# Scaled scatter with addition for the last experts, and reordered embedding loads, in a four-stage transformer kernel on one Trainium2 core

## The chip, the cores and the metric

The kernel runs on one core of one Trainium2 chip. The core has a matrix engine (PE, with its weight loads shown as PEld), a vector engine (DVE), an activation engine (ACT), a general engine (POOL), and a queue engine (SP) that only issues transfers; ACT and POOL issue transfers as well (shown as ACTq, POOLq, and for SP as SPq). 16 DMA engines carry the transfers. The metric is the device time of one execution in microseconds (us); the median of several runs counts.

## The reference, cut to what matters

Images are cut into patches and embedded, then four residual stages follow. The last one, which the change touches most, is a mixture of experts with two of eight experts for each token.

```python
h = _L0_tok_ref(x, ...)                                   # tokens @ W + b, cls token, positions
h = h + _L0_attn_ref(_layernorm(h, axis=-1), ...)         # causal attention, 16 heads
h = h + _L0_ffn_ref(_layernorm(h, axis=-1), ...)          # 8 experts, best one
h = h + _L1_attn_ref(_layernorm(h, axis=-1), ...)         # Mamba-2 block, GLU
h = h + _L1_ffn_ref(_layernorm(h, axis=-1), ...)          # 8 experts, best two

def _L1_ffn_ref(x, rw1, rb1, rw2, rb2, we1, be1, we2, be2):
    logits = jax.nn.silu(xt @ rw1 + rb1) @ rw2 + rb2
    _, idx = jax.lax.top_k(logits, K)                     # K = 2
    w = jax.nn.softmax(jnp.where(mask, logits, -jnp.inf), axis=1)
    h = jax.nn.silu(jnp.einsum('nd,edh->enh', xt, we1) + be1[:, None, :])
    eo = jnp.einsum('enh,ehd->end', h, we2) + be2[:, None, :]
    y = xt + jnp.einsum('ne,end->nd', w, eo)
```

There are 64 images of 37 tokens, 256 numbers each; an expert has 1024 hidden units. All is float32.

## The kernel before, in words

The 2368 tokens stand as 22 tiles of 111 rows (three images; the last tile is padded), in one SBUF tensor `h` of 128 x 22 x 256. Each stage is a block of five instruction streams, one for each engine, written by hand; they meet at semaphores. `run` (L44) lays out a loop over the tiles with a lag for each step, so an engine's order is the order of that list. At the end of a block `clear` (L93) frees the semaphores and makes all engines wait for each other: the next block starts when the last of them arrives, SP included.

`embed` (L358) is the first block. SP loads the embedding matrix `wT`, the tables `base` and `pos`, the identity, and then the patches of one tile after the other into four buffers (`load`, L389). PE waits for the four tables (L396), then for each tile multiplies six chunks (L402) and three tiles later turns the normalised tile round (`turn`, L291). ACT copies the turned tile out (`keep`, L300). Between these copies ACT issues loads: the four attention matrices one by one, and at tile 8 the 22 small tables of `weights` and `small` (L437 to L439, issued at L173).

`route_top2` (L869) opens the last expert stage. For each tile DVE normalises (L281, into four buffers `xn`), adds the result to `h` (L906), and SP writes the normalised tile to a DRAM table `x_rows` (L895). DVE may reuse a buffer of `xn` when that write has landed (L912). PE, ACT and DVE then work out the router's logits, and DVE a chain of small instructions that ends with the two scores of each token (L932), one number for each token in a 111 x 22 tile.

`Sparse.place` (L1564) sorts the tokens by expert, and for each of 44 blocks of 128 slots writes down which token stands in a slot (`source`) and to which row of a DRAM table `y_rows` its result goes (`target`). Each pair of token and choice has its own row; empty slots go to spare rows.

`Sparse.experts` (L1699) works through the blocks two at a time in different buffers. POOL gathers a block's rows (L1777) and four blocks later scatters its results (L1786). SP loads the weights of an expert when it changes. PE turns the rows (L1865), multiplies up (L1878) and down in three products of split numbers (L1891). DVE splits (L1944, L1949) and adds the output bias (`keep_y`, L1938). When all results are in DRAM, SP reads both rows of every token back into `yg` (L1841), DVE and POOL scale them by the scores and add them to `h` (L1962; L1792, L1797), and SP writes `h` out (L1851, L1853). The first expert stage uses the same class with one choice; its results are read back and added likewise.

A transfer that writes or reads a tile has as many rows as the tile: 111 in `x_rows`. The loads of `yg` and the stores of `out` are cut into 96 and 15 partitions (`CUTS`, L26).

## Time and profile before

| | us |
|---|---|
| median of 3 runs | 1621.91 (1621.36 to 1624.66) |
| the profiled execution, its own time | 1627.26 |
| its span, first to last instruction | 1625.5 |
| embedding, to the first attention instruction | 0 to 92 |
| router of the last stage | 1189 to 1232 |
| placing | 1233 to 1267 |
| the 44 blocks of experts | 1268 to 1587 |
| reading back, summing, writing out | 1587 to 1625.5 |

A row of the timeline says when a group of like instructions began, how long from its first to its last, the engine and line, what it writes and reads, and in brackets how long the engine was idle before and what ended that. A transfer's row on SPq, ACTq or POOL is the issue alone, not the transfer. A row of the windows gives, for a stretch, each engine's busy time, the granted PE clock as a share of full speed, the mean busy share of the 16 DMA engines, and what they moved in GB/s.

### The profile page before, as it was taken

To read this page: it belongs to the slowest core of one execution; us is meant where nothing else is said; L and a number is where in the kernel's file an instruction comes from. 1 tells how busy PE (TensorE), PEld (TensorE's weight loads), DVE (VectorE), ACT (ScalarE), POOL (GpSimd) and SP (SyncE) were. 2 spreads that over 40 slices of the span, in tenths; PEclk is the share of its full clock that TensorE was granted. 3 is DMA by queue.
4 is the path that set the end of the run, shared out by engine and by line. 5 is a ranking of instruction groups with operands and counts; after the bars stand their busy time and mean duration, and the time that the engine had idled before them with its cause. 6 is when DMAs were issued, how large, how long until landed. Compare 5 with 4: busy or idle time off the path is not lost. (4 is left out here: it accounts for less than half of the span.)

```text
span 1625.5 us, 31292 instructions
## 1 busy us (share of the span) xinstructions
PE 1333.5 (82%) x10198; PEld 1182.4 (73%) x10198; DVE 945.2 (58%) x1516; ACT 790.5 (49%) x1558; POOL 450.4 (28%) x507
## 2 busy tenths in 40 slices
PE   7789999999995469998347888988863699999990
PEld 5578888888874469998335656666562599999990
DVE  3535566666574735555664667767557355555555
ACT  0224444444441148776354444444331477777770
POOL 1310000000003212221344657666420122222214
PEclk9889999999995579999568999989986699999995
DMA  7300000000002153432300000000010512241227
GB/s 238 102 1 2 1 1 1 1 0 0 0 1 75 42 195 133 158 94 81 83 0 1 1 0 1 1 1 1 1 47 16 188 37 94 93 148 38 90 88 183
DMA packets 44627, 91.01 MB, mean 56 GB/s; under 512 B 10748, under 2 KB 31001, under 8 KB 39944
## 3 DMA queue, kind: packets, MB, share of 16 engines
q1 hardware_dynamic: 32656, 66.46, 12.8%
q0 software_dynamic: 6720, 18.36, 3.6%
q10 hardware_dynamic: 5176, 5.24, 1.0%
q8 instruction: 42, 0.69, 0.2%
q14 instruction: 33, 0.27, 0.1%
HBM read 189.51 MB, written 16.60 MB: 127 GB/s over the span
## 5 line engine op out<-in xcount | busy, mean ns | idle before, releaser
L1878 PE MATMUL ffn_ps<-ffn_xbT,ffn_w 128*128 128x128 f32 x2240 | 266.6, 278 | 1.1 <-DMA ffn_bias<-in_b 1.1
L1878 PEld LDWEIGHTS ffn_ps<-ffn_xbT,ffn_w 128*128 128x128 f32 x2240 | 260.7, 195 | 1.5 <-issue 1.5
L1914 ACT ACTIVATE ffn_hid<-ffn_ps,ffn_bias 128x128 f32<-128x128 f32 x560 | 159.8, 369 | 90.9 <-PE ffn_ps L1878 90.9
L1944 DVE TENSOR_TENSOR ffn_hid_low<-ffn_hid,ffn_hid_high 128x1024 fp32r<-128x1024 f32 x70 | 85.8, 1225 | 202.8 <-ACT ffn_hid_high L1920 202.8
L1949 DVE TENSOR_TENSOR ffn_w_low<-ffn_w,ffn_w_high 128x2048 fp32r<-128x2048 f32 x70 | 160.5, 2293 | 38.3 <-ACT ffn_w_high L1926 38.3
L1891 PE MATMUL ffn_ps<-ffn_w_high,ffn_hid_high 128*128 128x256 f32 x560 | 166.6, 297 | 12.7 <-issue 6.7
L1786 POOL DMA_INDIRECT ffn_y_rows<-ffn_yb,ffn_target x70 | 69.3, 990 | 340.2 <-DVE ffn_yb L1938 340.2
L1891 PE MATMUL ffn_ps<-ffn_w_low,ffn_hid_high 128*128 128x256 f32 x560 | 159.9, 286 | 0.0
L1891 PE MATMUL ffn_ps<-ffn_w_high,ffn_hid_low 128*128 128x256 f32 x560 | 159.9, 285 | 0.0
L1926 ACT ACTIVATE ffn_w_high<-ffn_w 128x2048 fp32r<-128x2048 f32 x70 | 133.1, 1901 | 0.2 <-DMA ffn_w<-in_W 0.2
L1891 PEld LDWEIGHTS ffn_ps<-ffn_w_high,ffn_hid_high 128*128 128x128 f32 x560 | 108.9, 194 | 18.7 <-issue 18.7
L1891 PEld LDWEIGHTS ffn_ps<-ffn_w_low,ffn_hid_high 128*128 128x128 f32 x560 | 109.2, 195 | 0.0
L1891 PEld LDWEIGHTS ffn_ps<-ffn_w_high,ffn_hid_low 128*128 128x128 f32 x560 | 108.9, 194 | 0.0
L1777 POOL DMA_INDIRECT ffn_xb<-ffn_x_rows,ffn_source x70 | 68.3, 976 | 144.0 <-POOLq L96 103.0
L687 DVE TENSOR_REDUCE top<-psS 111x8 f32<-111x888 f32 x44 | 47.6, 1083 | 76.0 <-PE psS L580 76.0
L515 POOL CAST xh<-xT 128x444 fp32r (+1 forms) x11 | 6.1, 554 | 306.6 <-PE psP L538 304.3
L651 ACT ACTIVATE pT<-psT 111x444 f32<-111x444 f32 x88 | 47.5, 540 | 85.1 <-PE psT L591 84.8
L640 ACT ACTIVATE qk<-psP 128x444 f32<-128x444 f32 x88 | 47.7, 542 | 62.1 <-PE psP L538 60.9
L1920 ACT ACTIVATE ffn_hid_high<-ffn_hid 128x1024 fp32r<-128x1024 f32 x70 | 74.1, 1059 | 2.2
L402 PE MATMUL psE<-tok_wT,patches 128*111 128x256 f32 x264 | 63.9, 396 | 12.8 <-DMA patches<-in_patchesT 11.5
L291 PE MATMUL ln_psT<-ident,ln_xn 111*128 111x111 f32 x132 | 30.8, 326 | 50.0 <-DVE ln_xn L281 40.5
L1472 DVE SCALAR_TENSOR_TENSOR m_xbc<-m_raw,conv_w,m_xbc 128x444 f32<-128x444 f32 (+1 forms) x108 | 65.2, 675 | 5.5 <-ACT m_xbc L1385 5.5
(259 smaller groups left out, 3383.6 us busy)
## 6 DMA issues: line engine op xcount, KB each, us to landing
ffn_w<-in_W SPq DMA_DIRECT2D x140, 1024.0 KB
ffn_bias<-in_b SPq DMA_DIRECT2D x70, 128.0 KB
patches<-in_patchesT SPq DMA_DIRECT2D x22, 333.0 KB
ffn_yg<-ffn_y_rows SPq DMA_DIRECT2D x21, 288.0 KB, 5.3
ffn_x_rows<-xr SPq DMA_DIRECT2D x22, 111.0 KB
ffn_x_rows<-ln_xn SPq DMA_DIRECT2D x22, 111.0 KB
out<-h SPq DMA_DIRECT2D x7, 288.0 KB
ffn_xb<-ffn_x_rows,ffn_source POOLq DMA_INDIRECT x70, 2.9
```

The source lines that it names most:

```text
L402: mm = nc.tensor.matmul(psE[0:TT, k % 2, 0:D], patches[:, k, kc, :], wT[:, kc, :], start=kc == 0, stop=kc == KP - 1)
L640: nc.scalar.activation(qk[:, (k // 2) % 2, 2 * n:2 * n + 2, :], psP[:, n % 2, 0:4 * TT].rearrange("p (c t) -> p c t", c=2), ACT.Copy).then ...
L1472: nc.vector.scalar_tensor_tensor(out=dst, in0=raw[:, ch, 0:images, tap:tap + TOK], scalar=conv_w[:, ch, tap:tap + 1], in1=dst, op0=ALU.mul ...
L1777: pool.indirect_dma_start(xb[:, b % 2, j, :], None, self.x_rows, bass.IndirectOffsetOnAxis(ap=self.source[:, at:at + 1], axis=0))\
L1786: pool.indirect_dma_start(self.y_rows, bass.IndirectOffsetOnAxis(ap=self.target[:, at:at + 1], axis=0), yb[:, d % 2, j, :], None).then_inc ...
L1878: mm = nc.tensor.matmul(ps1[:, (s * NU + u) % 4, q * BLOCK:(q + 1) * BLOCK], w1[:, s, kc, f * 128:(f + 1) * 128], xbT[:, s, kc, :], start= ...
L1891: mm = nc.tensor.matmul(ps2[:, (s * SUB + j) % 2, 0:D], x[:, s, f, j * 128:(j + 1) * 128], w[:, s, f, :], start=f + m == 0, stop=f == KF - ...
L1914: ins = nc.scalar.activation(hid[:, f, :], ps1[:, (s * NU + u) % 4, q * BLOCK:(q + 1) * BLOCK], ACT.Silu, bias=bias1[:, s, f:f + 1])
L1920: nc.scalar.activation(hidh[:, s, :, :], hid[:, :, :], ACT.Copy).then_inc(hid_high, 1)
L1926: nc.scalar.activation(w2h[:, s, :, :], w2[:, s, :, :], ACT.Copy).then_inc(w2_high, 1)
L1944: nc.vector.tensor_tensor(hidl[:, k % 2, :, :], hid[:, :, :], hidh[:, k % 2, :, :].bitcast(F32), ALU.subtract).then_inc(hid_low, 1)
L1949: nc.vector.tensor_tensor(w2l[:, k % 2, :, :], w2[:, k % 2, :, :], w2h[:, k % 2, :, :].bitcast(F32), ALU.subtract).then_inc(w2_low, 1)
```

## The change

In the last stage a result is scaled by its score before it leaves the core, and the DMA adds it to a row of `y_rows` that already holds `h`. For that the router stores `h` and the scores in DRAM, POOL gathers a score for each slot beside each block's rows, DVE multiplies (one instruction more for each block), and POOL's scatter adds; each scatter waits for the one before to land, the first for the stores of `h`. Reading back, summing and the stores of `h` go; one DRAM-to-DRAM copy of `y_rows` to `out` takes their place. In the embedding, tile 0's patches are loaded ahead of the matrix, which comes in three parts with a semaphore each; PE waits for each part and no longer for the tables; and the 22 small loads move from ACT at tile 8 to SP behind the last patches. The core of the diff:

```diff
@@ embed, sync
-            sp.dma_start(wT[:, :, :], a["tok_WT"].rearrange("(c p) d -> p c d", p=128)).then_inc(loaded, 16)
-            sp.dma_start(base[0:TT, :], a["cls_or_b"]).then_inc(loaded, 16)
-            sp.dma_start(pos[0:TT, :], a["pos"]).then_inc(loaded, 16)
-            sp.dma_start(ident[:, :], a["ident"]).then_inc(loaded, 16)
+            rows = a["tok_WT"].rearrange("(c p) d -> p c d", p=128)
 
             def load(i, k):
                 reused(sp, embedded, i, NP)
                 sp.dma_start(patches[:, k, :, :], a["patchesT"][:, i, :, :]).then_inc(patches_in[k], 16)
+                if isinstance(i, int) and i == 0:
+                    for j in range(WPARTS):
+                        at = slice(j * span, (j + 1) * span)
+                        sp.dma_start(wT[:, at, :], rows[:, at, :]).then_inc(wT_in[j], 16)
+                    sp.dma_start(base[0:TT, :], a["cls_or_b"]).then_inc(loaded, 16)
+                    sp.dma_start(pos[0:TT, :], a["pos"]).then_inc(loaded, 16)
+                    sp.dma_start(ident[:, :], a["ident"]).then_inc(loaded, 16)
             run(sp, NT, NP, [(0, load)])
+            weights.issue(sp)
+            small.issue(sp)
@@ embed, tensor
-            pe.wait_ge(loaded, 64)
+                    if isinstance(i, int) and i == 0 and kc % span == 0:
+                        pe.wait_ge(wT_in[kc // span], 16)
@@ embed, scalar
-                if isinstance(i, int) and i == 2 * len(Split.NAMES):
-                    weights.issue(act)
-                    small.issue(act)
@@ route_top2, sync
-            run(sp, NT, U, [(0, store_x)])
+            def store_h(i, k):
+                sp.wait_ge(h_done, i + 1)
+                through(sp, i, g["passed"])
+                sp.dma_start(ffn.sums_of(i), h[0:TT, i, :]).then_inc(ffn.h_rows_in, 16)
+            run(sp, NT, U, [(0, store_x), (1, store_h)])
             for k in range(U):
                 sp.wait_ge(x_stored[k], 16 * len(range(k, NT, U)))
+            sp.wait_ge(scores_done, 1)
+            for j in range(2):
+                sp.dma_start(ffn.score_rows[j * NTOK:(j + 1) * NTOK, :].rearrange("(i p) o -> p (i o)", p=TT),
+                             ffn.scores[j][0:TT, :], allow_slow_non_contiguous=True)\
+                    .then_inc(ffn.score_rows_in, 16)
@@ Sparse.place, vector
+                if C == 2:
+                    link(nc.vector.tensor_scalar(second[:], token[:], 0.0, None, ALU.max))
+                    link(nc.vector.tensor_copy(self.score_source[:], second[:]))
...
@@ Sparse.experts, gpsimd
+                        if self.adding:
+                            if b == 0:
+                                pool.wait_ge(self.score_rows_in, 32)
+                            pool.indirect_dma_start(
+                                self.slot_score[:, b:b + 1], None, self.score_rows,
+                                bass.IndirectOffsetOnAxis(ap=self.score_source[:, b:b + 1], axis=0))\
+                                .then_inc(score_in[b % 2], 16)
+                    if b >= 4 and self.adding:
+                        d = b - 4
+                        pool.wait_ge(y_scaled, d + 1)
+                        if d == 0:
+                            pool.wait_ge(self.h_rows_in, 16 * NT)
+                        else:
+                            pool.wait_ge(stored[(d - 1) % 2], ((d - 1) // 2 + 1) * 16)
+                        pool.indirect_dma_start(
+                            self.y_rows, bass.IndirectOffsetOnAxis(ap=self.target[:, d:d + 1], axis=0),
+                            yb[:, d % 2, 0, :], None, compute_op=ALU.add).then_inc(stored[d % 2], 16)
@@ Sparse.experts, sync (behind the last scatter)
+                if self.adding:
+                    flat = out.rearrange("b t d -> (b t) d")
+                    sp.dma_start(flat, self.y_rows[0:IMAGES * TOK, :]).then_inc(h_stored, 16)
+                    sp.wait_ge(h_stored, 16)
+                    return
@@ Sparse.experts, vector, keep_y
+                    if self.adding:
+                        dve.wait_ge(score_in[s], since(b, k, 16))
+                        dve.wait_ge(kept2, b + 1)
+                        nc.vector.tensor_scalar(yb[:, s, 0, :], yb[:, s, 0, :], self.slot_score[:, at], None,
+                                                ALU.mult).then_inc(y_scaled, 1)
```

SP's own order at the start of the program, before:

```order
L384 DMA tok_wT<-in_tok_WT 128x6x256
L385 DMA base<-in_cls_or_b 111x256
L386 DMA pos<-in_pos 111x256
L387 DMA ident<-in_ident 128x128
L391 DMA patches<-in_patchesT 128x666 x6
```

and now:

```order
L391 DMA patches<-in_patchesT 128x666
L395 DMA tok_wT<-in_tok_WT 128x2x256 x3
L396 DMA base<-in_cls_or_b 111x256
L397 DMA pos<-in_pos 111x256
L398 DMA ident<-in_ident 128x128
L391 DMA patches<-in_patchesT 128x666 x5
```

The patches of tile 0 moved ahead of everything; those of tile 1 still stand behind all tables.

SP's order in the router of the last stage (`route_top2`), before, from its first six tiles through its loop (L895 is the store of a normalised tile, L62 the loop's start) to the block's end:

```order
L895 DMA ffn_x_rows<-ln_xn 111x256 x6
L62 UNCONDITIONAL_BRANCH
L62 ISA
L895 ISA
L895 DMA ffn_x_rows<-ln_xn 111x256
...
L895 DMA ffn_x_rows<-ln_xn 111x256
L62 REGISTER_ALU
L62 COMPARE_AND_BRANCH
L869 UNCONDITIONAL_BRANCH
```

and now, in the first tiles and at the block's end:

```order
L906 DMA ffn_x_rows<-ln_xn 111x256 x2
L911 DMA ffn_y_rows<-h 111x256
L906 DMA ffn_x_rows<-ln_xn 111x256
L911 DMA ffn_y_rows<-h 111x256
...
L911 DMA ffn_y_rows<-h 111x256
L917 DMA ffn_score_rows<-ffn_score 111x22x1 x2
```

Between two stores of `x_rows` there is now a store of the same size, and two element-wise stores stand between the last tile and the block's end.

POOL's order at the start of the last experts, before:

```order
L1777 DMA ffn_xb<-ffn_x_rows,ffn_source 128x256 x5
L1786 DMA ffn_y_rows<-ffn_yb,ffn_target 10516x256
L1777 DMA ffn_xb<-ffn_x_rows,ffn_source 128x256
L1786 DMA ffn_y_rows<-ffn_yb,ffn_target 10516x256
L1777 DMA ffn_xb<-ffn_x_rows,ffn_source 128x256
```

and now, at its first blocks and where the scatters begin:

```order
L1814 DMA ffn_xb<-ffn_x_rows,ffn_source 128x256
L1821 DMA ffn_slot_score<-ffn_score_rows,ffn_score_source 128x1
L1814 DMA ffn_xb<-ffn_x_rows,ffn_source 128x256
L1821 DMA ffn_slot_score<-ffn_score_rows,ffn_score_source 128x1
...
L1821 DMA ffn_slot_score<-ffn_score_rows,ffn_score_source 128x1
L1833 DMA ffn_y_rows<-ffn_yb,ffn_target 8074x256
L1814 DMA ffn_xb<-ffn_x_rows,ffn_source 128x256
```

The second gather of rows now stands behind a gather of scores.

## Rows read from the trace of the kernel before

**Rows 1.** Windows of five stretches; columns as told above, in parentheses the instructions.

```profile
1300.00:1430.00 130.00, 130.00 (x1114) 128.42 (x1113) 73.89 (x59) 104.22 (x211) 37.34 (x38) 1.00 0.22 73
...
1207.00:1223.00 16.00, 15.94 (x150) 15.74 (x149) 9.56 (x32) 9.26 (x32) 0.00 (x0) 1.00 0.20 72
...
1606.00:1619.00 13.00, 0.00 (x0) 0.00 (x0) 11.63 (x18) 0.00 (x0) 8.18 (x11) 0.50 1.00 271
...
51.00:51.50 0.50, 0.00 (x0) 0.00 (x0) 0.00 (x0) 0.00 (x0) 0.00 (x0) 0.50 0.28 15
51.50:52.00 0.50, 0.00 (x0) 0.00 (x0) 0.00 (x0) 0.00 (x0) 0.00 (x0) 0.50 0.18 10
```

**Rows 2.** Timeline of the tail, behind the last product.

```profile
1586.74 0.42 DVE L1938 TENSOR_TENSOR ffn_yb<-ffn_ps,ffn_bias 128x256 f32<-128x256 f32 x1 [4.41 <-PE ffn_ps L1891]
1587.44 0.97 POOL L1786 DMA_INDIRECT ffn_y_rows<-ffn_yb,ffn_target  x1 [3.86 <-DVE ffn_yb L1938]
1589.92 14.10 SPq L1841 DMA_DIRECT2D ffn_yg<-ffn_y_rows  x28
...
1618.33 0.33 SPq L1853 DMA_DIRECT2D out<-h  x1
```

**Rows 3.** Waits of SP's queue: total us, times, longest us.

```profile
SPq L898 <- DMA ffn_x_rows<-ln_xn: 5.2, 2, 4.7
...
SPq L1710 <- DMA out<-h: 4.6, 1, 4.6
```

**Rows 4.** Timeline of the embedding: first product, tiles 1, 11 and 12, the stall.

```profile
11.54 12.36 PE L402 MATMUL psE<-tok_wT,patches 128*111 128x256 f32 x48 [11.54 <-DMA patches<-in_patchesT]
...
38.05 0.52 ACTq L173 DMA_DIRECT2D bo<-in_bo  x1
...
39.94 1.75 ACTq L173 DMA_DIRECT2D less_e<-in_number_less_e  x1
...
46.21 0.42 DVE L419 TENSOR_TENSOR h<-psE,base 111x256 f32<-111x256 f32 x1 [1.34 <-PE psE L402]
...
55.14 0.60 ACT L300 ACTIVATE xT<-ln_psT 128x222 f32<-128x222 f32 x2 [16.74 <-issue]
...
60.51 0.42 DVE L419 TENSOR_TENSOR h<-psE,base 111x256 f32<-111x256 f32 x1 [12.86 <-PE psE L402]
...
63.30 0.42 DVE L419 TENSOR_TENSOR h<-psE,base 111x256 f32<-111x256 f32 x1 [1.34 <-PE psE L402]
```

**Rows 5.** Timeline: SP's last patches, and the embedding's last copy.

```profile
60.65 14.68 SPq L391 DMA_DIRECT2D patches<-in_patchesT  x6
...
90.83 0.36 ACT L300 ACTIVATE xT<-ln_psT 128x222 f32<-128x222 f32 x1 [0.98 <-PE ln_psT L291]
```

**Rows 6.** Timeline of the last router: two normalised tiles, and its last instruction.

```profile
1207.05 0.41 DVE L281 TENSOR_SCALAR ln_xn<-h,ln_mv,ln_rstd 111x256 f32 x1 [0.53 <-issue]
...
1221.16 0.41 DVE L281 TENSOR_SCALAR ln_xn<-h,ln_mv,ln_rstd 111x256 f32 x1 [0.58 <-DMA ffn_x_rows<-ln_xn]
...
1232.26 0.18 DVE L932 TENSOR_TENSOR ffn_score<-r_top,ffn_score 111x22 f32<-111x22 f32 x1
```

**Rows 7.** SP's stores of normalised tiles: duration ns min/median/max, first and last start us.

```profile
L895 SPq DMA_DIRECT2D ffn_x_rows<-ln_xn x22: 245/246/263, 1191.3 to 1223.1; - x22
```

**Rows 8.** Timeline of the experts' start.

```profile
1268.33 1.08 POOL L1777 DMA_INDIRECT ffn_xb<-ffn_x_rows,ffn_source  x1 [73.98 <-POOLq L96]
...
1269.72 0.97 POOL L1777 DMA_INDIRECT ffn_xb<-ffn_x_rows,ffn_source  x1 [0.30 <-issue]
...
1275.52 0.69 PE L1865 MATMUL ffn_psX<-ident,ffn_xb 128*128 128x128 f32 x2 [1.13 <-DMA ffn_xb<-ffn_x_rows,ffn_source]
```

**Rows 9.** One block of the experts: DVE idle, POOL's scatter; all scatters' landing.

```profile
1557.88 1.23 DVE L1944 TENSOR_TENSOR ffn_hid_low<-ffn_hid,ffn_hid_high 128x1024 fp32r<-128x1024 f32 x1 [2.46 <-ACT ffn_hid_high L1920]
...
DMA to landing us min/median/max: 2.4/2.4/4.1
```

**Rows 10.** DMA issues: KB each, median us from issue to landing.

```profile
Wq_raw<-in_Wq ACTq DMA_DIRECT2D x1, 1024.0 KB, 6.1
```

More of the change, by code:

```diff
@@ L374, in embed @@
         patches_in = [sem(f"patches_in{s}", c) for s in range(NP)]
+        WPARTS = 3
+        wT_in = [sem(f"wT_in{j}", c) for j in range(WPARTS)]
+        span = KP // WPARTS
         mhalf_set = sem("mhalf_set", c)
@@ L404, in project, with turn @@
                 mm.then_inc(embedded, 1)
-            run(pe, NT, NP, [(0, project), (3, lambda i, k: ln.turn(pe, i, k))])
+            def turn(i, k):
+                if isinstance(i, int) and i == 0:
+                    pe.wait_ge(loaded, 48)
+                ln.turn(pe, i, k)
+            run(pe, NT, NP, [(0, project), (3, turn)])
         @block.vector
@@ L1691, in _ @@
                 link(nc.vector.tensor_copy(self.target[:], empty[:]))
-                if C == 2:
-                    link(nc.vector.tensor_scalar(second[:], token[:], float(NTOK), None, ALU.is_ge))
-                    link(nc.vector.scalar_tensor_tensor(out=token[:], in0=second[:], scalar=-float(NTOK),
-                                                        in1=token[:], op0=ALU.mult, op1=ALU.add))
                 link(nc.vector.tensor_scalar(token[:], token[:], 0.0, None, ALU.max))
@@ L1736, in experts @@
             kept2 = sem(n + "kept2", c)
+            score_in = [sem(f"{n}score_in{j}", c) for j in range(2)]
+            y_scaled = sem(n + "y_scaled", c)
             stored = [sem(f"{n}stored{j}", c) for j in range(2)]
@@ L1797, in add @@
                     nc.gpsimd.tensor_tensor(h[0:p, i, :], h[0:p, i, :], y, ALU.add).then_inc(added_pool, 1)
-                for _ in sum_tiles(pool, shares[1], add):
-                    pass
+                if not self.adding:
+                    for _ in sum_tiles(pool, shares[1], add):
+                        pass
             @block.sync
@@ L1951, in _ @@
                 run(dve, NB, 2, [(1, rest_of_hid), (1, rest_of_w2), (2, keep_y)])
+                if self.adding:
+                    return
                 taken = 0
@@ L1965, in _ @@
                 for i in sum_tiles(dve, shares[0], add):
-                    if out is None:
-                        statistics(i)
-                        taken = i
-                if out is None:
-                    statistics(NT)
+                    statistics(i)
+                    taken = i
+                statistics(NT)
 def host_arrays(v):
```

49 lines of the change are left out of this document (26 added, 23 removed).

## The prediction, made before the changed kernel ran

> **What bounds the kernel now.** I read four views in this order: the windows by stage, the timeline of the tail, the timeline of the embedding, and the timeline and waits of the last router. The reader is to see in them that each stage has its own limit, so each edit is priced in its own stage.
>
> In the 44 blocks of experts PE is the bound: it is busy for all of 130 us at full clock, DVE for 74, POOL for 37, and the DMA engines for 0.22 [rows 1]. The tail has no product in it: the bias add of the last block starts at 1586.74, its scatter is issued at 1587.44, SP goes on at 1589.92, the read-back alone takes 14.1 us to issue, and the last store to `out` is issued at 1618.33 [rows 2]; the engines move 271 GB/s at a share of 1.00 [rows 1]. The embedding has a stall: ACT issues its small loads from 38.05 to 55.14 and is late with its copies by 16.74; tile 12's add comes at 60.51, 14.30 after tile 11's, where the next tile takes 2.79 [rows 4]. The last router runs at the pace of its own stores: nine tiles from 1207.05 to 1221.16 are 1.57 us each, DVE waits for a store in most of them [rows 6], and the DMA share is a flat 0.20 at 72 GB/s [rows 1]. 0.20 of 16 engines is 3.2: a 111-row tile keeps about three engines busy, and 113.7 KB in 1.57 us is those 72 GB/s. These three have no room; the other thirteen idle.
>
> **The embedding.** The stall goes: 14.30 - 2.79 = 11.5 us. The earlier patches let PE begin tile 0 sooner, but tile 1's patches still stand behind all tables on SP's queue. They land where tile 0's did (11.54), plus their own 341 KB at 271 GB/s, 1.3 us; tile 1 started a tile later (12.36 us for four, 3.1 each) [rows 1, 4]. Gain 3.1 - 1.3 = 1.8, between 0 and 3.1. Against it, SP now issues the 22 small loads behind the last patches. That issue ends at 75.33 [rows 5], now at 62.0; the loads took 17.1 on ACT [rows 4], so SP is free at 79.1, while the last copy ends at 91.19 - 13.3 = 77.9 [rows 5]. The block's end waits for SP: 1.2 lost (0 to 3). The embedding gives 11.5 + 1.8 - 1.2 = 12.1. The tables that attention wants are first of the 22, so nothing there is late.
>
> **The router of the last stage.** A store of `h` of the same 111 rows now goes between every two stores of `x_rows`. Since the three engines are full, each adds its 1.57. Tile 21 is normalised when tile 17's store has landed, with 16 stores of `h` ahead of it: 25.1 later, so DVE's chain, which ended at 1232.44 [rows 6], ends at 1257.5. SP waits for the last `x_rows` store. It landed at 1223.35 + 5.2 = 1228.6 [rows 3, 7]; now 20 stores of `h` are ahead: + 31.4, 1260.0. SP is the later one: 27.6 lost (0 if `h` found free engines, 29 at most with the last two stores).
>
> Then SP issues the two score stores. Each writes 111 x 22 = 2442 single numbers, one run of four bytes each because the table's order is transposed. With the same 111 rows on three engines that is 814 runs for each engine, 1628 for both. Issuing is not free when work is outstanding: a store issue takes 0.25 us [rows 7], but the fifth small load on ACT, behind four that put some 127 rows on the same engines (bo, mask and rms_w of 111 rows, 37 for each engine, gate 16), took 1.75 [rows 4]. I read this as a queue that holds some 130 rows for an engine and then holds the issuer. So SP is held while the last two `h` stores (3.1) and about 1500 runs are worked off, and the block's end, and placing behind it, with SP. The price of a run is not in this trace. From below: loads of 32-byte rows, 0.28 of 16 engines for 0.5 us at 15 GB/s (234 rows), are 9.6 ns a row; the next window (0.18, 10 GB/s, 156 rows) gives 9.2, with 2.9 engines busy [rows 1]. From above: a 1 KB row of these stores, 1.57 us / 37 = 42 ns. A run of four bytes is nearer to the 32-byte row: 1500 x 9.6 = 14.4. Together 0.5 + 3.1 + 14.4 = 18.0, between 0.5 (SP not held, the stores lie beside placing's 34 us) and 66.6.
>
> The Trainium skill, "DMA: Bandwidth & Descriptors", section Specifications, says that a transfer below 512 bytes is read, modified and written. By that a four-byte store would cost more than the 32-byte loads that I took; no row here shows such a store.
>
> **Placing and the experts.** Two small DVE instructions more, 0.2 each as the like one of 0.18 [rows 6]: 0.4. POOL's second gather of rows now waits behind a gather of scores: 1.4, the distance of two gathers now (1268.33 to 1269.72), and PE's first product waits for that second gather [rows 8]: 1.4 lost. In the blocks the scaling takes about 0.42, as the bias add does [rows 2], and falls into the 2.46 that DVE idles before its split [rows 9]; without that cover it would be 44 x 0.42 = 18. POOL gets three issues of 1.0 where it had two, in the 7.1 us of a block (1275.52 to 1586.74 over 44 [rows 2, 8]; 37 of 130 busy now [rows 1]), and its gathers run about two blocks ahead. The scatter waits for the one before: its landing took 2.4, at most 4.1 [rows 9], an adding one perhaps twice that, and has 7.1. Behind it only the gathers queue, with their lead. I count nothing.
>
> **The tail.** Now it is 1625.5 - 1587.16 = 38.3 from the end of the last bias add. After the change: the wait and scaling 0.46; POOL's start 0.28 [rows 2]; the adding scatter 4.1 (the longest landing [rows 9]; 2.4 to 8); the copy of 2368 KB. For the copy, 1 MB landed 6.1 after issue [rows 10], and the other 1344 KB at 271 GB/s [rows 1] are 5.1: 11.2, between 8 and 18 (that, if reading and writing DRAM share those 271). Then the end: SP waited 4.6 behind the last issue (1618.66) [rows 2, 3], to 1623.3; 2.2 remain. Sum 18.2 with SP's turn; gain 20.1 (12 to 25).
>
> **Sum.** -12.1 + 27.6 + 18.0 + 0.4 + 1.4 - 20.1 = +15.2 us. The profiled execution took 1627.26 of its own, 1.8 around its span; it would take 1642.5. It lies 5.35 above the median of the runs shown, 1621.91, so the median becomes 1637.
>
> **Rivals.** Small writes at double price: the read-modify-write as a mechanism of this kernel, each run twice a 32-byte row, 19.2 ns; 1500 runs 28.8, so 1651. For it: these runs are written to DRAM, and the short rows that I priced are read from it. Against it: two windows of short rows agree on 9.2 and 9.6 [rows 1], so their handling, not their bytes, is what is paid. The rule is that of the Trainium skill named above.
>
> Full price of a row: if a run costs a row's 42 ns whatever its size, the score stores take 66.6 and the time is 1685. The 9.2 to 9.6 ns of loads speak against it.
>
> SP is not held: the score stores are queued at once and land beside placing. Then 17.5 less: 1619.5. The issue of 1.75 speaks against it, but that was one load behind quite other sizes.
>
> The `h` stores are hidden (the other side): the 1.57 of a tile is PE's and not the stores', as PE is busy 15.94 of 16.00 in that window [rows 1], and the engines would carry twice as much. Then 27.6 less: 1609.5, faster. Its place is the router's 22 tiles, and it decides from the point where two stores fit into 1.57 us. Against it: DVE, not PE, is waited for, and it waits for the store [rows 6].
>
> That the change doesn't do what it says: the stall could only move, with SP's 22 loads holding the block's end for all their 17 us; that would cost 11 of the 12.1 gained and end near 1648, inside the range.
>
> **How the numbers follow.** Forecast 0.46, double price 0.16, full price 0.13, SP not held 0.15, `h` hidden 0.10. From no change this kernel can be told at about 0.2% (3.2 us: 1618.7 to 1625.1). The forecast and both price rivals lie above it but for 0.03 of the forecast (+3.2 at a small copy and an early start): slower 0.72. SP not held sits at 1619.5, within by 0.09 and faster by 0.06; with `h` hidden, faster is 0.16 and the same 0.12. The range 1613 to 1680 leaves out `h` hidden and most of the full price, under 0.2. The forecast's own range is 1626 to 1648.
>
> **What would show it.** Right: tiles of the last router at 3.1 us, with DVE waiting for the store and a DMA share still near 0.20; SP's second score issue lasting some 10 us or more and placing starting near 1267 (1233.5 - 12.1 + 45.6); no gap at tile 12; last bias add to the end about 18. Wrong: router tiles at 1.6; two score issues of under 1 us; PE idle in the blocks, or a scatter's landing above 7.1; a copy above 18.

## The result, and the profile after

The changed kernel is slower by 0.39%: 1631.39 us against 1624.75 for the kernel before (medians of 17 runs each on one chip), ratio 1.0039, 95% interval 1.0024 to 1.0054. The forecast was 1637.0, in the range of 1613 to 1680; it stood on a kernel before of 1621.91, 2.8 less than the median here. The profiled execution took 1634.41 us with a span of 1632.5, which is 7.0 more than the span before.

The timeline of the changed kernel, in five places: the embedding, the last router's end, the start of placing, a late change of weights, and the tail.

```profile
4.78 5.02 PE L411 MATMUL psE<-tok_wT,patches 128*111 128x256 f32 x12 [4.78 <-DMA tok_wT<-in_tok_WT]
11.62 8.02 PE L411 MATMUL psE<-tok_wT,patches 128*111 128x256 f32 x36 [1.82 <-DMA patches<-in_patchesT]
...
72.68 0.90 SPq L173 DMA_DIRECT2D lanes<-in_lanes  x2
...
76.00 0.55 POOL L525 CAST xh<-xT 128x444 fp32r<-128x444 f32 x1 [2.12 <-SPq L468]
...
1224.43 0.41 DVE L281 TENSOR_SCALAR ln_xn<-h,ln_mv,ln_rstd 111x256 f32 x1 [2.14 <-DMA ffn_x_rows<-ln_xn]
1227.39 0.41 DVE L281 TENSOR_SCALAR ln_xn<-h,ln_mv,ln_rstd 111x256 f32<-111x256 f32 x1 [2.01 <-DMA ffn_x_rows<-ln_xn]
...
1240.07 0.18 DVE L953 TENSOR_TENSOR ffn_score<-r_top,ffn_score 111x22 f32<-111x22 f32 x1
1240.41 9.53 SPq L917 DMA_DIRECT2D ffn_score_rows<-ffn_score  x2
1251.01 0.22 DVE L1666 CAST ffn_ones<-ones 111x111 bf16<-111x111 f32 x1 [10.75 <-PEq L96]
...
1561.27 5.46 PE L1927 MATMUL ffn_ps<-ffn_xbT,ffn_w 128*128 128x128 f32 x32 [2.24 <-DMA ffn_bias<-in_b]
1561.97 0.41 DVE L1987 TENSOR_TENSOR ffn_yb<-ffn_ps,ffn_bias 128x256 f32<-128x256 f32 x1
1573.05 0.42 DVE L1987 TENSOR_TENSOR ffn_yb<-ffn_ps,ffn_bias 128x256 f32<-128x256 f32 x1
...
1616.70 0.42 DVE L1987 TENSOR_TENSOR ffn_yb<-ffn_ps,ffn_bias 128x256 f32<-128x256 f32 x1 [4.89 <-PE ffn_ps L1940]
...
1617.87 1.55 POOL L1833 DMA_INDIRECT ffn_y_rows<-ffn_yb,ffn_target  x1 [4.23 <-DVE ffn_yb L1993]
1621.74 0.68 SPq L1895 DMA_DIRECT2D out<-ffn_y_rows  x1
```

The reader is to see five things. PE begins its first product at 4.78 instead of 11.54 [rows 4], and SP's last small load is issued by 73.6, before the embedding ends. The last two tiles of the router are 2.96 apart, others 3.16, where the kernel before had 1.57 [rows 6]. SP's two score stores hold the queue for 9.53, and placing starts 10.8 after the router's last instruction. PE waits 2.24 for a bias behind new weights, and from one bias add to the next (1561.97 to 1573.05) it took 11.08, where most blocks have 6.66 to 6.90. The span ends 10.8 behind the issue of the output copy.

Windows of the changed kernel: the router's, the last of its stores and the score stores', the one behind them, and the experts' (start and end, length, busy time and count of PE, PEld, DVE, ACT and POOL, PE clock, DMA share, GB/s).

```profile
1207.00:1223.00 16.00, 14.82 (x73) 14.36 (x73) 4.57 (x15) 4.86 (x16) 0.00 (x0) 0.50 0.20 72
...
1241.00:1242.00 1.00, 0.00 (x0) 0.00 (x0) 0.00 (x0) 0.00 (x0) 0.00 (x0) 0.50 0.20 73
...
1242.50:1243.00 0.50, 0.00 (x0) 0.00 (x0) 0.00 (x0) 0.00 (x0) 0.00 (x0) 0.50 0.27 10
...
1243.00:1259.00 16.00, 2.69 (x24) 2.60 (x24) 4.63 (x17) 0.00 (x0) 0.00 (x0) 0.50 0.35 2
1260.00:1261.00 1.00, 0.00 (x0) 0.00 (x0) 0.93 (x3) 0.00 (x0) 0.00 (x0) 0.50 0.07 0
...
1300.00:1430.00 130.00, 126.67 (x1074) 125.25 (x1074) 77.30 (x72) 103.72 (x210) 94.43 (x52) 0.99 0.37 90
```

The queues of 1243 to 1259 (packets, MB, share of 16 engines):

```profile
q1 hardware_dynamic: 4316, 0.02, 35.1%
```

The DMA share adds up what all packets took. 0.351 of 16 engines for 16 us, over 4316 packets, is 20.8 ns each, and 5.6 of them were under way at a time.

In the router the DMA share is still 0.20 at 72 GB/s, exactly as before [rows 1], with half as many tiles: the same three engines are full. The granted clock fell to half speed there (0.50, 1.2 GHz), behind a PE that waited in every tile. In the experts the DMA share rose from 0.22 to 0.37 and POOL's busy time from 37 to 94 us of 130 [rows 1].

Where the 7.0 us are, by landmarks of the timelines, for all kernels of this study. The columns are in us: first attention instruction; first normalise of the last router; from there to the first gather of the experts (router, gap and placing); from that to the end of the last bias add; from there to the span's end; the span.

| | attention at | router at | to first gather | experts | tail | span |
|---|---|---|---|---|---|---|
| before | 91.97 | 1190.85 | 77.5 | 318.8 | 38.3 | 1625.5 |
| after | 76.00 | 1170.89 | 115.4 | 330.8 | 15.4 | 1632.5 |
| embedding part alone | 76.34 | 1178.40 | 77.4 | 317.8 | 39.0 | 1612.7 |
| scatter part alone | 92.46 | 1188.26 | 115.3 | 330.2 | 16.0 | 1649.7 |
| `h` stores cut | 78.03 | 1169.67 | 102.0 | 329.5 | 15.6 | 1616.7 |
| score stores cut | 75.72 | 1174.27 | 114.4 | 328.3 | 15.3 | 1632.2 |
| all three cut | 75.54 | 1175.00 | 94.2 | 329.6 | 15.9 | 1614.6 |
| score stores late | 79.72 | 1172.98 | 105.8 | 329.9 | 15.2 | 1623.9 |
| `h` and score stores late | 78.47 | 1171.77 | 77.6 | 328.1 | 15.2 | 1592.7 |
| no score gathers | 76.26 | 1169.21 | 115.5 | 330.2 | 15.4 | 1630.3 |
| plain scatter | 76.20 | 1168.34 | 115.5 | 324.3 | 14.3 | 1622.4 |
| late, `x` stores cut | 75.56 | 1168.72 | 77.3 | 326.2 | 16.3 | 1588.4 |
| the same, score gather later | 77.98 | 1170.25 | 77.2 | 326.5 | 15.3 | 1589.2 |
| embedding part, `x` stores cut | 76.09 | 1168.77 | 76.7 | 316.6 | 37.4 | 1599.5 |

After against before: embedding -16.0; the untouched stages between attention and router -4.0 (1098.9 to 1094.9; the scatter part alone, with the same code there, has 1095.8, the embedding part alone 1102.1, so this column moves by several us between executions, from 1091.6 to 1102.1 over the table); router, gap and placing +37.9; experts +12.0; tail -22.9. Sum 7.0. The first column moves too: the twelve kernels with the new `embed` have 75.54 to 79.72, so its gain is 12.3 to 16.4, and the 16.0 is that of one execution.

### The profile page after: what moved, and what is told of

Same layout as the page of the kernel before. It is cut to its first block and busy times, and to the rows that moved or that the text cites. A ratio compares the mean times of both kernels' runs of the same rounds, so it can differ in the third digit from the quotient of the medians.

```text
span 1632.5 us, 31474 instructions
## 1 busy us (share of the span) xinstructions
PE 1351.8 (83%) x10198; PEld 1202.1 (74%) x10198; DVE 940.5 (58%) x1528; ACT 790.0 (48%) x1558; POOL 587.2 (36%) x531
## 3 DMA queue, kind: packets, MB, share of 16 engines
q1 hardware_dynamic: 35728, 65.16, 12.1%
## 5 line engine op out<-in xcount | busy, mean ns | idle before, releaser
L1814 POOL DMA_INDIRECT ffn_xb<-ffn_x_rows,ffn_source x70 | 93.2, 1331 | 178.1 <-POOLq L96 111.9
L1821 POOL DMA_INDIRECT ffn_slot_score<-ffn_score_rows,ffn_score_source x44 | 98.7, 2244 | 13.4 <-DMA ffn_y_rows<-ffn_yb,ffn_target 7.0
L1833 POOL DMA_INDIRECT ffn_y_rows<-ffn_yb,ffn_target x44 | 71.1, 1615 | 63.4 <-DVE ffn_yb L1993 47.6
L1244 POOL TENSOR_TENSOR m_R_high<-upto,dA_high 111x888 fp32r<-111x888 f32 x22 | 38.3, 1739 | 97.2 <-PE psSeg L1367 97.2
L1841 POOL DMA_INDIRECT ffn_y_rows<-ffn_yb,ffn_target x26 | 25.6, 986 | 128.4 <-DVE ffn_yb L1987 128.4
```

The costliest lines, as they stand in the source:

```text
L1814: pool.indirect_dma_start(xb[:, b % 2, j, :], None, self.x_rows, bass.IndirectOffsetOnAxis(ap=self.source[:, at:at + 1], axis=0))\
L1821: pool.indirect_dma_start(self.slot_score[:, b:b + 1], None, self.score_rows, bass.IndirectOffsetOnAxis(ap=self.score_source[:, b:b + 1], ...
L1833: pool.indirect_dma_start(self.y_rows, bass.IndirectOffsetOnAxis(ap=self.target[:, d:d + 1], axis=0), yb[:, d % 2, 0, :], None, compute_op ...
```

## Experiments

Each of them was timed against the kernel before on its own chip. A ratio has its 95% interval in brackets.

### The two parts, each alone

The first kernel is the kernel before with the new `embed`:

```diff
-            pe.wait_ge(loaded, 64)
+                    if isinstance(i, int) and i == 0 and kc % span == 0:
+                        pe.wait_ge(wT_in[kc // span], 16)
+            weights.issue(sp)
+            small.issue(sp)
```

> The kernel before with the embedding part of the change alone. Theory (the two parts add up, and the profile of the changed kernel shows the embedding's share whole): attention's first POOL row came 16.0 us earlier there, so this kernel takes about 1609, ratio 0.990; router and experts as before (tiles of the last router 1.57 us apart). Rival A (what the embedding gains is given back later, in weights that now come late or in the clock): 1614 to 1620, ratio above 0.993. Rival B (the 12.1 us of the prediction): 1613.

Measured: 1606.49, ratio 0.9871 [0.9856, 0.9886]. The second has everything of the change but this:

> The kernel before with the scatter part of the change alone, the embedding as before. Theory (the parts add up): the changed kernel took 6 us more than before and the embedding alone 20 less, so this takes 24 to 27 us more than before, about 1650, ratio 1.015 to 1.017. Rival (part of what the embedding alone gained was not there in the changed kernel, since its profile shows 16): 22 us more, 1647, ratio 1.0135.

Measured: 1649.39, ratio 1.0131 [1.0105, 1.0156], 22 us more than before, the rival's number. The embedding is worth 16 us at its own end in these comparisons of profiles (91.97 to 76.00 or 76.34; 92.46 to 76.00), and 12 to 16 over all kernels of the table. In medians it is 21 us beside the old scatter and 15 beside the new one (0.9871 against 1.0039/1.0131 = 0.9909). The intervals meet, and I found no stage that holds the difference: that the parts add up is shown to about 5 us only.

### The stores of the last router

`h` cut at partition 96 (96 and 15, as `CUTS` has it), all else as changed:

```diff
-                sp.dma_start(ffn.sums_of(i), h[0:TT, i, :]).then_inc(ffn.h_rows_in, 16)
+                for p, q in CUTS:
+                    sp.dma_start(rows[p:q, :], h[p:q, i, :]).then_inc(ffn.h_rows_in, 16)
```

> The changed kernel with each tile's store of h cut at partition 96, as two DMAs of 96 and 15 partitions. Theory (a store of 111 partitions falls on 3 of 16 DMA engines, and 22 more of them double what the 3 have to move): the tiles of the last router go from 3.16 us apart back to between 1.45 and 1.7, the router from 69.4 to 41 to 44, and the whole about 27 us less than the changed kernel, near 1604. Rival A (SP's issuing bounds it, 0.44 to 1.71 us for a store of h and 0.26 to 2.1 for one of x): one more issue for each tile, so no gain or a loss, 1631 to 1640. Rival B (PE at half clock and one more consumer of h bound it): no gain, 1631.

Measured: 1613.31, ratio 0.9918 [0.9893, 0.9943], so by the two ratios some 20 us less than the changed kernel, not 27. Only 13.4 of them lie between the first normalise and the first gather (115.4 to 102.0). Its stores of `x` in the router (duration ns min/median/max, first and last start), and two windows:

```profile
L906 SPq DMA_DIRECT2D ffn_x_rows<-ln_xn x22: 251/252/1352, 1170.1 to 1210.4; - x22
```

```profile
1180.00:1196.00 16.00, 14.02 (x115) 13.56 (x115) 7.31 (x24) 7.69 (x26) 0.00 (x0) 0.90 0.39 121
1201.00:1209.00 8.00, 8.00 (x43) 8.00 (x43) 3.02 (x9) 2.62 (x9) 0.00 (x0) 0.50 0.34 109
```

The issues of `x_rows` are back at 252 ns, from a median of 1182 with the uncut `h` stores. The DMA share is 0.39 instead of 0.20 and the rate 121 GB/s instead of 72: that the uncut stores stood on three engines is shown. The Trainium skill, "DMA: Bandwidth & Descriptors", section "Why a DMA increments its semaphore by 16 and not by 1", has the rule: the number of engines is the largest one up to 16 that divides the outermost dimension of both sides, which for 111 = 3 x 37 is 3, and for 96 is 16. The shares before and behind the cut agree.

What kept the rest of the 27: up to 1201 most tiles are 1.8 to 2.3 us apart, with three issues of SP for each. The clock is at half speed already in the last part of the first window (0.90 on average), PE is then busy all the time, and once DVE can run no further ahead of it the tiles are 2.65 us apart. From the first normalise to the chain's end it took 57.4, with the uncut stores 69.4, before 41.6.

The scores cut:

```diff
+                for p, q in CUTS:
+                    sp.dma_start(rows[p:q, :], ffn.scores[j][p:q, :], allow_slow_non_contiguous=True)\
+                        .then_inc(ffn.score_rows_in, 16)
```

> The changed kernel with the two stores of scores cut at partition 96, four DMAs instead of two. Theory (SP was held 9.5 us by 2442 writes of 4 bytes on 3 engines): the gap between the router's last DVE step and the placing's first, 10.7 us, falls to 2 to 4, the whole about 8 us less than the changed kernel, near 1623. Rival A (SP is held by making 2442 descriptors, however many engines take them, 3.8 ns for each): no gain, 1631. Rival B (what is not waited for there is waited for at the first score gather): gap small, the experts' start later by as much, 1629 to 1631.

Measured: 1632.81, ratio 1.0031 [1.0019, 1.0043], no gain to speak of. All three stores cut:

> The changed kernel with all three stores of the last router (h, x, scores) cut at partition 96. Theory: the gains of both single cuts, 27 and 8, and some 3 us more because the tiles' period was set by 3 engines for x alone too (1.57 to 1.44 us or less): router from 69.4 to 38 to 42, the whole 36 to 40 us less than the changed kernel, 1592 to 1596, ratio to the kernel before 0.980 to 0.983. Rival A (SP's issuing takes the place of the 3 engines: 4 DMAs for each tile at 0.26 to 0.45 us are 1.0 to 1.8 us): router 45 to 50, the whole 1600 to 1605. Rival B (issue bound already): 1631 or more.

Measured: 1614.85, ratio 0.9926 [0.9912, 0.994], no better than the `h` stores alone. The score stores of the two kernels in the timeline, the first with `h` uncut, the second with everything cut:

```profile
1243.96 8.33 SPq L919 DMA_DIRECT2D ffn_score_rows<-ffn_score  x4
...
1253.36 0.22 DVE L1667 CAST ffn_ones<-ones 111x111 bf16<-111x111 f32 x1 [9.55 <-PEq L96]
```

```profile
1229.50 3.31 SPq L923 DMA_DIRECT2D ffn_score_rows<-ffn_score  x4
...
1233.88 0.22 DVE L1671 CAST ffn_ones<-ones 111x111 bf16<-111x111 f32 x1 [4.53 <-PEq L96]
```

The hold fell only in the second. With only `h` cut it was 8.07. But these are single executions, and two kernels further below, whose code is the same up to the experts, have 8.79 and 3.15 for the same four cut stores. So which cut removes the hold is not shown.

The cut writes are also where the share shows what it counts:

```profile
1232.00:1234.00 2.00, 0.00 (x0) 0.00 (x0) 0.12 (x1) 0.00 (x0) 0.00 (x0) 0.50 1.73 2
```

A share of 1.73 of 16 engines can only be packets that overlap on one engine, almost two at a time. The 5.6 under way with the uncut stores are then three engines with almost two writes each.

Cutting all three made SP the bound of the router for a while: four issues for each tile, SP without a wait (0.2 us in all from 1180 to 1225), mostly 2.0 to 2.6 us for each tile, and from 1204 on PE busy all the time at half clock besides. The router took 54.4 against 57.4 with `h` alone cut, and the way to the first gather is 7.8 shorter. The untouched stages of that profile are 7.8 longer (1099.5 to 1091.6), and the medians show no gain: what the further cuts are worth isn't resolved.

### The stores moved to where SP is idle

Nothing reads the rows of `h` or the scores while the slots are placed, and SP has nothing to do there. First only the score stores were moved, uncut:

```diff
         # Sparse.place
+            @block.sync
+            def _(sp):
+                if self.adding:
+                    for j in range(2):
+                        sp.dma_start(self.score_rows[j * NTOK:(j + 1) * NTOK, :].rearrange("(i p) o -> p (i o)", p=TT),
+                                     self.scores[j][0:TT, :], allow_slow_non_contiguous=True)\
+                            .then_inc(self.score_rows_in, 16)
```

> The changed kernel with its two stores of scores, not cut, issued by SP while the slots are placed; the 22 stores of h stay in the last router. Theory (the gap of 10.7 us between the router's chain and placing is SP held by these two stores and nothing else; their writes then lie beside 35 us of placing): gap about 1 us, router 69 us as in the changed kernel, the first gather 9 to 10 us earlier, the whole 1621 to 1623, ratio to the kernel before 0.998 to 0.999. Rival (the backlog of h on the 3 engines holds SP at the router's end too): gap 3 to 6 us, 1625 to 1627.

Measured: 1622.97, ratio 0.998 [0.9958, 1.0002]. The gap is 1.05, the way to the first gather 9.6 shorter. SP is held as before, beside placing:

```profile
1243.46 8.65 SPq L1636 DMA_DIRECT2D ffn_score_rows<-ffn_score  x2
```

So the gap was these two stores alone. Then all stores of `h` too, as two transfers behind the cut score stores:

```diff
-            run(sp, NT, U, [(0, store_x), (1, store_h)])
+            run(sp, NT, U, [(0, store_x)])
         # Sparse.place, behind the stores of scores
+                rows = self.y_rows[0:NTOK, :].rearrange("(n p) d -> p n d", p=TT)
+                for p, q in CUTS:
+                    sp.dma_start(rows[p:q], g["h"][p:q, :, :]).then_inc(self.h_rows_in, 16)
```

> The changed kernel with the stores of h and of the scores taken out of the last router and issued by SP while the slots are placed: first the scores, cut at partition 96, then all of h in two DMAs. The stores of x are as they were. Theory (the router was lengthened by the 22 stores of h beside those of x, and SP's hold by the score stores kept the next stage shut; both are free where SP has nothing else): router 41 to 43 us from its first normalise to its chain's end (69.4 in the changed kernel), the gap behind it about 1 us (10.7), placing 35.3, so 37 us less than the changed kernel, about 1595, ratio to the kernel before 0.980 to 0.982. Rival A (SP's held stores now delay the first experts' weights, or the first scatter waits for h): 1598 to 1606. Rival B (the router is long because of something else in the change, PE's half clock there or the wait order on SP): router over 50 us, 1605 or more.

Measured: 1594.27, ratio 0.98 [0.9776, 0.9825]: the theory's number. In its timeline SP's two groups of stores end 17 us before its first load of weights, and placing starts 1.14 behind the chain; its router's window is that of the kernel before [rows 1]:

```profile
1214.04 8.80 SPq L1634 DMA_DIRECT2D ffn_score_rows<-ffn_score  x4
1222.88 9.19 SPq L1638 DMA_DIRECT2D ffn_y_rows<-h  x2
1249.54 0.38 SPq L1873 DMA_DIRECT2D ffn_w<-in_W  x1
...
1214.08 0.22 DVE L1667 CAST ffn_ones<-ones 111x111 bf16<-111x111 f32 x1 [1.14 <-PEq L96]
```

```profile
1185.00:1201.00 16.00, 16.00 (x156) 15.94 (x155) 9.36 (x32) 9.72 (x34) 0.00 (x0) 1.00 0.20 72
```

The clock is at 1.00 here. The four cut score stores held SP for 8.80 with no backlog at all in front of them, against 3.31 above. The next two kernels of this line issue exactly the same stores there (first `x` stores cut, then also the score gather later):

```profile
1210.63 8.79 SPq L1636 DMA_DIRECT2D ffn_score_rows<-ffn_score  x4
```

```profile
1212.08 3.15 SPq L1636 DMA_DIRECT2D ffn_score_rows<-ffn_score  x4
```

So how long SP is held by cut score stores differs between executions of the same code up to there, and isn't explained.

### The stores of `x`, cut

> As the kernel with the stores of h and scores moved into placing, and the stores of x in the last router cut at partition 96 too. Theory (in the kernel before already, 111 KB on 3 engines at 1.57 us for each tile set the router's period; two issues of 0.43 us for each tile fit into it): period at most 1.45 us, router 37 to 39 us, 3 to 4 us less than without this cut, about 1591. Rival (DVE, PE at its clock, or the landing of a store behind which the buffer is free sets the period of 1.45 to 1.57 anyway): no difference, or 1 us more for the second issue.

Measured: 1591.37, ratio 0.9789 [0.9769, 0.9808].

> The kernel before with the embedding part and with the stores of x in the last router cut at partition 96; nothing of the scatter part. Theory (111 partitions on 3 engines set the period of 1.57 us for each tile): the cut is worth 2 to 3 us here too, 1603 to 1604 where the embedding alone has 1606; against it the kernel with late stores, 1591, shows that the scatter part is worth 12 us once its stores are out of the router. Rival (the cut gains nothing where DVE has only these waits): 1606.

Measured: 1601.53, ratio 0.9855 [0.9829, 0.9882]. The period of the normalises fell (22 of them in 29.3 instead of 31.3, 1.4 us each), but the way to the first gather is only 0.3 and 0.7 shorter in the table. The window of the first of the two kernels shows why: PE is busy for all of it.

```profile
1180.00:1196.00 16.00, 16.00 (x158) 16.00 (x158) 10.60 (x33) 9.73 (x34) 0.00 (x0) 1.00 0.27 78
```

PE was 15.94 of 16 busy already in the kernel before [rows 1]; it stands right behind the stores as the next bound, and DVE only runs further ahead of it. The medians' gains of 3 and 5 us are not in this stage, and the intervals overlap.

### The experts

The next two kernels leave out a part of the work, so their output isn't the model's; they only price that part. Without the gathers of scores (`slot_score` set to 1 once on POOL, and DVE's wait for each gather gone):

> The changed kernel without the gathers of a score for each slot: slot_score is set to 1 once, so the results are scaled by 1 and not by the router's scores. Theory (the experts' 12 us are POOL's: with three indirect DMAs for each block its queue is full, 84 of 100 us, and gathers of x and scatters come late where weights change): from the first gather to the last bias add 319 to 323 us instead of 330.8, the whole 8 to 12 us less than the changed kernel, 1621 to 1625. Rival A (the adding scatter is what collides with the weight loads): 328 to 331, the whole 1630 to 1633. Rival B (only the first two blocks gain, where the second gather of x stands behind one of scores): 328, the whole 1629.

Measured: 1635.21, ratio 1.0062 [1.0043, 1.0081]. The experts took 330.2: no gain at all, and my theory of a full POOL queue fell. With a plain scatter (`compute_op=ALU.add` taken out):

> The changed kernel with a plain scatter in place of the adding one, so that a token's row holds one expert's result and not the sum. Theory (POOL's queue is full through the score gathers above all; the adding costs 0.6 us of each scatter's issue and 1.5 us of its landing): the experts 2 to 4 us less than 330.8, the end behind the last scatter 1 to 2 us less, the whole 3 to 5 us less than the changed kernel, 1627 to 1630. Rival A (the adding scatter is what collides with the weight loads and holds the rest up): experts 319 to 323, the whole 1620 to 1624.

Measured: 1625.24, ratio 1.0003 [0.9987, 1.0019]. The experts took 324.3, 6.5 less: the rival's direction, two thirds of its size. POOL's issues of the changed kernel and of this one (line, tiles, count, busy us, mean ns, idle before them and its ends):

```profile
L1821 POOL DMA_INDIRECT ffn_slot_score<-ffn_score_rows,ffn_score_source x44 | 98.7, 2244 | 13.4 <-DMA ffn_y_rows<-ffn_yb,ffn_target 7.0 <-issue 6.4
L1833 POOL DMA_INDIRECT ffn_y_rows<-ffn_yb,ffn_target x44 | 71.1, 1615 | 63.4 <-DVE ffn_yb L1993 47.6 <-DMA ffn_y_rows<-ffn_yb,ffn_target 15.8
L1814 POOL DMA_INDIRECT ffn_xb<-ffn_x_rows,ffn_source x44 | 67.8, 1541 | 130.6 <-POOLq L96 111.9 <-issue 12.2 <-PE ffn_psX L1914 6.5
```

```profile
L1821 POOL DMA_INDIRECT ffn_slot_score<-ffn_score_rows,ffn_score_source x44 | 46.3, 1053 | 13.4 <-DMA ffn_y_rows<-ffn_yb,ffn_target 9.1 <-issue 4.3
L1814 POOL DMA_INDIRECT ffn_xb<-ffn_x_rows,ffn_source x44 | 43.7, 993 | 130.6 <-POOLq L96 111.9 <-issue 12.4 <-PE ffn_psX L1914 6.2
L1833 POOL DMA_INDIRECT ffn_y_rows<-ffn_yb,ffn_target x44 | 43.4, 987 | 160.5 <-DVE ffn_yb L1993 160.5
```

The adding makes all three kinds of issue longer, the gathers too, though nothing changed in them. The queues in 1300 to 1430, the changed kernel first, then the plain one (packets, MB, share of 16 engines):

```profile
DMA packets 5816, 11.72 MB, mean 90 GB/s; under 512 B 1750, under 2 KB 4438, under 8 KB 5014
...
q0 software_dynamic: 3894, 4.60, 21.3%
```

```profile
DMA packets 4130, 11.45 MB, mean 88 GB/s; under 512 B 1728, under 2 KB 2240, under 8 KB 3360
...
q0 software_dynamic: 2256, 4.60, 11.4%
```

The same 4.60 MB of POOL's queue fall into 1638 more packets, some 96 for each of 17 scatters, and take nearly twice the engines' time. Between 512 B and 2 KB there are 2688 packets instead of 512: 2176 more, which is 128 for each scatter, one for each of its rows. Where an expert changes, its weights stand beside that traffic. The waits of PE in the experts (total us, times, longest), first changed, then plain:

```profile
PE ffn_psX L1914 <- DMA ffn_xb<-ffn_x_rows,ffn_source: 13.2, 2, 9.8
PE ffn_ps L1927 <- DMA ffn_bias<-in_b: 5.2, 3, 2.2
```

```profile
PE ffn_psX L1914 <- DMA ffn_xb<-ffn_x_rows,ffn_source: 12.8, 2, 9.8
...
PE ffn_ps L1927 <- DMA ffn_bias<-in_b: 2.5, 3, 1.0
```

The two longest blocks, 11.08 and 11.21 in the changed kernel, are 7.89 and 8.17 with the plain scatter, and 11.14 and 11.19 without the score gathers. So 6.2 of the 6.5 us lie in two blocks. The first of them in both kernels, and PE's row in the plain one:

```profile
1561.97:1573.05 11.08, 11.08 (x86) 11.08 (x85) 4.25 (x5) 6.55 (x15) 4.69 (x4) 0.85 0.36 81
```

```profile
1559.19:1567.08 7.89, 7.89 (x72) 7.89 (x71) 4.21 (x5) 6.38 (x15) 2.90 (x3) 1.00 0.21 59
...
1556.93 3.83 PE L1927 MATMUL ffn_ps<-ffn_xbT,ffn_w 128*128 128x128 f32 x32 [0.72 <-DMA ffn_bias<-in_b]
```

PE waited 2.24 ahead of the block instead of 0.72, and the same 32 products behind that wait took 5.46 instead of 3.83: the granted clock was 0.85 over the block, with PE busy for all of it, instead of 1.00. At the second block the wait is 2.19 instead of 1.00, with the same 5.46 and 3.83. Together these are 2.7 of wait and 3.3 of clock, 6.0 of the 6.2. The scatter's own landing in both kernels:

```profile
DMA to landing us min/median/max: 3.6/3.9/9.8
```

```profile
DMA to landing us min/median/max: 2.4/2.4/4.1
```

That the adding scatter is the larger part of the 12 us is shown; that it acts through late weights, and as much again through the half clock behind the wait for them, is read from the waits and windows. The Trainium skill, "Collectives: The Full Stack", section "Stop ④ — SDMA + CCE: where bytes move and the add happens", calls the addition in a DMA read-read-write "with the add free in between". By the queue's rows here the adding scatter is not free for the engines that carry it: its data come and go in more packets, and everything beside them is later.

Of the 5.5 us left in the plain kernel (324.3 against 318.8), PE's wait for the first gathers has 2.3 more than the kernel before (12.8 to 10.5), and the wait for a bias 2.2 more (2.5 to 0.3). The order of the first gathers was tried on the late kernel:

```diff
-                        if self.adding:
+                    if self.adding and 1 <= b <= NB:
...
-                                bass.IndirectOffsetOnAxis(ap=self.score_source[:, b:b + 1], axis=0))\
-                                .then_inc(score_in[b % 2], 16)
+                            bass.IndirectOffsetOnAxis(ap=self.score_source[:, b - 1:b], axis=0))\
+                            .then_inc(score_in[(b - 1) % 2], 16)
```

> As the kernel with late stores and the stores of x cut, and each block's gather of scores issued behind the next block's gather of x, so that the first two gathers of x stand together as in the kernel before. Theory (of the experts' 12 us, some 2 are the second gather of x behind one of scores; the rest is the adding scatter's time on the DMA engines and does not move): experts 324 to 326 instead of 326 to 328, the whole 1 to 3 us less, 1589 to 1590. Rival (the first products wait for weights, which land later, so the order of the gathers is hidden): no difference, 1591.

Measured: 1591.23, ratio 0.9795 [0.9767, 0.9822], and 326.5 in the experts: no difference. PE's wait for the first gathers is 0.7 shorter (12.7 to 12.0), and the 1.4 us that I had charged for this order are not seen in the stage.

The version with late stores and cut `x` stores, 1591.37, beats both kernels: 2.1% below the kernel before. Against the embedding part with the same cut (1601.53) the scatter is worth 10 us once its stores are out of the router: 21.1 gained in the tail, 9.6 lost in the experts.

## Why the prediction was right or wrong

The sign was right, and the time within the range; the forecast was 15.2 us of loss, the medians give 6.6 (0.39%) and the profiles 7.0. That the total came as near as it did is partly luck, as errors of both signs stand in the sum.

- **Embedding, -12.1: measured -16.0** in this profile, 12.3 to 16.4 over all with the new `embed`. The stall went as told. The start was mis-sized here: 4.2 us earlier, not 1.8 (the third tile's add at 17.09 instead of 21.34). With the matrix in three parts PE worked from 4.78 and did not wait for all the tables, but it still waited 1.82 for tile 1's patches, and 3.59 in the kernel with the score stores late, whose third add came at 20.82. The 1.2 for a late SP did not come, since it had ended its loads at 73.6 and the last copy ended at 75.2.
- **Router, +27.6: measured +27.8** (69.4 instead of 41.6). Three engines at 72 GB/s and a second store for each tile gave 3.16 us for a tile, and the last tile was normalised 24.8 later (forecast 25.1). Moving these stores out gave the 41.2 back. That the sum agrees is luck in its last part: the 2.5 forecast on top were SP's wait for the last `x` store, but the score stores followed DVE's chain at once (1240.07 to 1240.41). What came instead is 3.0 us more between the last normalise and the chain's end (12.9 instead of 9.9), with the clock at 0.50. I had not seen this half clock, which came with a waiting PE; with `h` cut, PE at half clock kept the late tiles at 2.65.
- **Score stores, +18.0: measured +9.7.** SP is held, placing with it, and moving the two stores away returned 9.6: that much was right. The term that failed is the number of runs for which it is held. The backlog of `h` was there, but shorter: the rate is still 73 GB/s from 1241 to 1242, so it took 1.8 of the hold and not 3.1. All 4884 writes then lasted from about 1242.3 to 1260.5, 18 us, and SP was let go at 1249.9, behind 7.6 of them: some 700 of an engine's 1628 runs, not 1500. The reading of a queue of some 130 rows doesn't hold, as about 900 runs for each engine were still unwritten then; what sets the length of the hold stays open.
- **The price of a run, 9.6 ns.** It agrees with the 11 ns that 18 us on three engines give, but by luck. The 9.2 and 9.6 of the loads were share x time over rows. By that same reading the score writes took 20.8 ns each, and only because almost two were under way on each engine did the time come to 11. So the rival of a double price, 19.2 ns, was right for what one write takes, and wrong for the time, which stayed near the lower price. It rested on the Trainium skill's rule on transfers under 512 bytes ("DMA: Bandwidth & Descriptors", Specifications); the 20.8 ns agree with it, but the runs don't show that reading and modifying is the reason.
- **Placing, +0.4: measured about +0.45.** Right.
- **Experts, +1.4: measured +12.0. This is the step that failed.** "I count nothing" was said of the scatter because its own wait had room: 7.1 us for a landing of about 4. Its landing was 3.9 in the median, but 9.8 at the longest, and POOL waited four times, 15.8 us in all, for the scatter before. So the prediction's own sign of being wrong, a landing above 7.1, is there, and so is an idle PE in the blocks. I priced only the median wait and POOL's queue, not what an adding scatter does to the 16 engines that the weights use as well, nor the clock behind a late weight. The share had been 0.22 on average, and the average hid the moments where an expert changes.
- **Tail, -20.1: measured -22.9.** The adding scatter landed in 3.9, where 4.1 was forecast. The copy is the next row; it landed 9.7 behind its issue where 11.2 was forecast, and only 1.1 followed to the end where 2.2 was.

```profile
out<-ffn_y_rows SPq DMA_DIRECT2D x1, 2368.0 KB, 9.7
```

Four errors partly cancelled: +10.6 in the experts, against -8.3 at the score stores, -3.9 in the embedding and -2.8 in the tail. The rest of the difference is the -4.0 of untouched stages, which is within what that column moves. For the same reasons placing started at 1251.0 and not near 1267.

## What to carry to other kernels

Put a store where its queue and its engines are idle, not where its data are first ready: the same stores cost 37 us in the router and nothing in the stage behind it. Look at the outermost size of a transfer before adding a second one to a loop: 111 rows at a share of 0.20 are a full lane, and a cut helps only while the issuing queue has room. When an operation is replaced by an adding one, price its time on the DMA engines at the moments when something large stands beside it, not its own wait alone. A share of the DMA engines counts packets that overlap, so a price read from it is not a time.

## What the runs showed of the hardware that I had not expected

- A scatter with addition took nearly twice the DMA time of a plain one (POOL's queue at 21.3% of the engines instead of 11.4% for the same bytes), and made every other issue of POOL longer, gathers of scores from 1053 to 2244 ns. Each of its 128 rows was a packet of its own.
- In the experts each of two waits of PE for 2.2 us was followed by half clock, and the 32 products behind it took 5.46 us instead of 3.83. With waits of 0.72 and 1.00 at these places the granted clock stayed at 1.00.
- 4884 writes of four bytes lasted 18 us on three engines, 20.8 ns each with almost two at a time on an engine, and the issuer was held for 9.5. Spread by a cut at 96, the hold was 3.2 or 3.3 twice and over 8 three times, with both in kernels of the same code up to there; what decides it stays open.
- The granted clock of the last router was 0.50 when its tiles waited for stores, and 1.00 in the same stage with the `h` stores gone.
